# A graph block: VectorE's first chunks among the splits of B, b0 added behind the loop, and comparisons on adjacent 2-byte elements from PSUM

**Profiler page.** How to read it: one execution, slowest core, us unless ns; L and a number is a source line. 1 busy time by engine, 2 the same in 40 slices (tenths; PEclk the granted TensorE clock), 3 DMA queues, 4 the chain that set the end, 5 groups by cost and what they waited for, 6 DMA issues and landing times.

```text
span 1120.6 us, 19927 instructions
## 1 busy us (share of the span) xinstructions
PE 803.1 (72%) x5034; PEld 454.4 (41%) x5038; DVE 905.5 (81%) x2678; ACT 856.9 (76%) x1274; POOL 818.4 (73%) x835
## 2 busy tenths in 40 slices
PE   6505887787687785886867858868778688841597
PEld 6502444444343342443434425434334244420365
DVE  7599888888697896996978869969789699875474
ACT  4653988988599697896987969969879789810375
POOL 5577777777777777777777777777777777774772
PEclk9955998998899898998998989989989799975699
DMA  8619876877688676886886768768768687774353
GB/s 215 175 54 297 241 218 198 236 227 213 173 247 243 198 227 186 253 235 176 250 237 197 226 190 252 231 177 249 221 197 241 189 244 228 219 226 153 94 151 101
DMA packets 80055, 232.02 MB, mean 207 GB/s; under 512 B 19222, under 2 KB 39190, under 8 KB 66775
## 3 DMA queue, kind: packets, MB, share of 16 engines
q1 hardware_dynamic: 53047, 174.44, 49.1%
q0 software_dynamic: 26768, 56.54, 21.5%
q10 hardware_dynamic: 144, 0.13, 0.1%
HBM read 115.40 MB, written 115.65 MB: 206 GB/s over the span
## 4 chain that ended last, share of the span: by engine, by line
POOL 61%; issue 23%; DVE 7%; DMA 4%; PE 4%; ACT 0%; DVEq 0%; POOLq 0%; ACTq 0%; SPq 0%
POOL ring L500 57%; POOL ring L529 4%; DMA ring<-B_rows,src_t 2%; PE pM L722 2%; DVE ring L1116 2%; DVE edges L1029 1%; DVE oh_lo L1065 1%; DVE ring L1128 1%; DVE AB L1019 1%; PE pT L713 1%; DVE AB L1035 1%; DMA X<-x_dram 0%; ACT AB L553 0%; PE pO L873 0%; DVE oh_hi L1072 0%
## 5 line engine op out<-in xcount | busy, mean ns | idle before, releaser
L500 POOL DMA_INDIRECT ring<-B_rows,src_t x760 | 754.1, 992 | 243.0 <-issue 228.0
L790 PE MATMUL pM<-edges,AB 128*128 128x384 bf16 x2352 | 606.0, 341 | 0.0
L790 PE MATMUL pM<-edges,tiles 128*128 128x384 bf16 x1176 | 403.5, 343 | 208.9 <-DVE edges L1055 160.0
L608 ACT ACTIVATE edges<-w_both,tiles 128x384 bf16<-128x384 f32 x840 | 441.3, 601 | 109.3 <-PE pM L790 106.7
L1116 DVE SCALAR_TENSOR_TENSOR ring<-ring,drop 128x128 f32<-128x128 f32 x760 | 259.5, 341 | 97.7 <-DMA ring<-B_rows,src_t 66.6
L611 ACT ACTIVATE edges<-edges,ones 128x1920 bf16<-128x1920 bf16 x168 | 318.4, 1895 | 5.5
L790 PEld LDWEIGHTS pM<-edges,AB 128*128 128x128 bf16 x2352 | 238.8, 102 | 148.9 <-issue 28.0
L1128 DVE SCALAR_TENSOR_TENSOR ring<-ring,keep 128x128 f32<-128x128 f32 x832 | 285.2, 343 | 0.0
L790 PEld LDWEIGHTS pM<-edges,tiles 128*128 128x128 bf16 x1176 | 118.7, 101 | 357.2 <-DVE edges L1055 202.0
L1055 DVE TENSOR_SCALAR edges<-pT,tiles 128x384 bf16<-128x384 f32 x336 | 204.2, 608 | 36.3 <-issue 36.3
L1065 DVE TENSOR_TENSOR oh_lo<-pO,lo_b 128x512 bf16<-128x512 f32 x208 | 141.7, 681 | 19.1 <-PE pH L753 17.8
(11 more groups left out here) (144 smaller groups left out, 386.0 us busy)
## 6 DMA issues: line engine op xcount, KB each, us to landing
run_rows<-ring SPq DMA_DIRECT2D x103, 1024.0 KB, 5.1
ring<-edge_attr_dram SPq DMA_DIRECT2D x104, 448.0 KB
ring<-B_rows,src_t POOLq DMA_INDIRECT x760, 2.7
ring<-edge_attr_dram SPq DMA_DIRECT2D x104, 60.0 KB
X<-x_dram SPq DMA_DIRECT2D x6, 448.0 KB, 6.8
B_rows<-AB SPq DMA_DIRECT2D x6, 448.0 KB, 3.0
out_dram<-ring SPq DMA_DIRECT2D x7, 256.0 KB, 2.9
ring<-edge_attr_dram SPq DMA_DIRECT2D x73, 4.0 KB
```

Of the source, the lines that this page charges most:

```text
L500: pool.indirect_dma_start(gat[:, s, j, :], None, B_rows, bass.IndirectOffsetOnAxis(ap=src_t[:, k0 + j:k0 + j + 1], axis=0)).then_inc(signa ...
L608: ins = act.activation(oh_act[r][:, k, :], names_sb, ACT.Abs, bias=node_neg[:, t:t + 1])
L790: mm = pe.matmul(pGT[q], B_parts[part][:, t, :], hot, start=(t == 0 and part == 0), stop=(t == NT - 1 and part == 2))
```

**Starting point.**

| What | Before |
|---|---|
| Median of three runs | 1120.83 us |
| Profiled execution, and its span | 1122.29 us, 1120.6 us |
| GpSimd (POOL) busy | 818.4 us (73%) |
| VectorE (DVE) busy | 905.5 us (81%) |
| ScalarE (ACT) busy | 856.9 us (76%) |
| TensorE (PE) busy | 803.1 us (72%) |
| The chain that ended last | GpSimd 61%, issue 23%, VectorE 7%, DMA 4%, TensorE 4% |

**Reference program.**

```python
h = relu(layernorm(x))
msg = concat([h[dst], h[src] - h[dst]]) @ W0.T + b0
x = x + relu(segment_max(msg, dst))
h = relu(layernorm(x))
agg = segment_sum(edge_attr, dst)
x = x + (relu(relu(concat([h, agg, u]) @ W1 + b1) @ W2 + b2) @ W3 + b3)
```

**Modification.** The comparisons of VectorE read 2-byte elements in PSUM: `names` become keys (node number plus 8192, as the bits of a bf16), stored to DRAM and loaded back to all partitions for each loop, and copied to PSUM by VectorE; the counting tables are laid out so that adjacent elements are adjacent steps, against constants `low_of` and `high_of` in PSUM. ScalarE reads `names` from SBUF, where a DMA spreads them. TensorE reads the tables with a stride. VectorE's chunks 0 to 2 of the first loop stand among the splits of B, ScalarE scales A behind its splits, and b0 is added to A behind the loop.

```diff
+KEY = 8192
...
+        QUAD = CHUNK // 2
+        oh_lo = sb("oh_lo", [P, SLOTS, 2, P, QUAD], BF16)
+        oh_hi = sb("oh_hi", [P, SLOTS, NT, CHUNK], BF16)
...
-        names_row = sb("names_row", [1, EPICK])
-        names_sb = w0_both[:, 0:EPICK]
+        names_more = sb("names_more", [P, EPICK])
+        names = [names_more[:], w0_both[:, 0:EPICK]]
+        keys_sb = fix[:, 0:EPICK // 2]
...
+        KEYS = EPICK // 2
+        key_words = [pT[:, q, 0:KEYS] for q in range(2)]
+        keys = [w.bitcast(BF16) for w in key_words]
+        low_words = pT[:, 0, KEYS:KEYS + P * QUAD // 2]
+        high_words = pT[:, 1, KEYS:KEYS + NT * CHUNK // 2]
+        low_of = low_words.bitcast(BF16).rearrange("p (n k) -> p n k", k=QUAD)
+        high_of = high_words.bitcast(BF16).rearrange("p (n k) -> p n k", k=CHUNK)
...
+            def of_loop(table, i):
+                return table[(i + 1) * SLOTS - ON_PE:(i + 1) * SLOTS, :].rearrange(
+                    "(a r) e -> a (r e)", a=1).to_broadcast([P, EPICK])
+
             def load_names(i):
+
+                if i == FIRST + 1:
+                    for h in range(2):
+                        sp.wait_ge(a_taken[h], NG)
+                elif i > FIRST + 1:
+                    sp.wait_ge(oh_far, (i - FIRST - 1) * (NT // PERIOD))
+                sp.dma_start(names[i % 2], of_loop(pe_names, i)).then_inc(names_in, 16)
+
+            def load_keys(i):
+
                 if i > FIRST:
-                    sp.wait_ge(names_ready, i - FIRST)
-                sp.dma_start(names_row[:], pe_names[(i + 1) * SLOTS - ON_PE:(i + 1) * SLOTS, :]
-                             .rearrange("(a r) e -> a (r e)", a=1)).then_inc(names_in, 16)
+                    sp.wait_ge(keys_taken, i - FIRST)
+                sp.dma_start(keys_sb.bitcast(BF16), of_loop(pe_keys, i)).then_inc(keys_in, 16)
...
-            for g in peeled(act, NG):
-                for h in range(2):
-                    take_scaled(g, h, a_ready, a_taken, slice(D, 2 * D), pM[:, 2 + h])
...
+            for g in peeled(act, NG):
+                for h in range(2):
+                    take_scaled(g, h, a_ready, a_taken, slice(D, 2 * D), pM[:, 2 + h])
...
-                    ins = act.activation(oh_act[r][:, k, :], names_sb, ACT.Abs, bias=node_neg[:, t:t + 1])
+                    ins = act.activation(oh_act[r][:, k, :], names[q], ACT.Abs, bias=node_neg[:, t:t + 1])
...
-                    mm = pe.matmul(pH[:, 0:NT], oh_lo[:, s, j, :], oh_hi[:, s, j, :], start=False, stop=False,
+                    mm = pe.matmul(pH[:, 0:NT], oh_lo[:, s, j // QUAD, :, j % QUAD], oh_hi[:, s, :, j], start=False, stop=False,
...
-            broadcast_names(FIRST, 0)
...
-            dve.wait_ge(a_taken[0], NG)
-            dve.wait_ge(a_taken[1], NG)
-            dve.tensor_tensor(A, A, pT[:, 1, P:2 * P].rearrange("p (a d) -> p a d", a=1).to_broadcast([P, NT, D]),
-                              ALU.add).then_inc(dve_own, 1)
...
-                dve.tensor_scalar(oh_dve_at(q * (used + 1) + m), names[q], node_col[:, t:t + 1],
+                dve.tensor_scalar(oh_dve_at(q * (used + 1) + m), keys[q], node_key[:, t:t + 1],
                                   None, ALU.is_equal).then_inc(oh_dve_ready, 1)
...
-                    oh_lo[:, s, h * n:(h + 1) * n], iota_f.rearrange("p (a q) -> p a q", a=1).to_broadcast([P, n, P]),
-                    lo_b[:, bass.ds(k0, n)].rearrange("p (k a) -> p k a", a=1).to_broadcast([P, n, P]),
+                    oh_lo[:, s, h], low_of,
+                    lo_b[:, bass.ds(k0, QUAD)].rearrange("p (a k) -> p a k", a=1).to_broadcast([P, P, QUAD]),
                     ALU.is_equal).then_inc(onehots, 1)
...
-                    oh_hi[:, s], iota_f[:, 0:NT].rearrange("p (a q) -> p a q", a=1).to_broadcast([P, CHUNK, NT]),
-                    hi_b[:, bass.ds(k0, CHUNK)].rearrange("p (k a) -> p k a", a=1).to_broadcast([P, CHUNK, NT]),
+                    oh_hi[:, s], high_of,
+                    hi_b[:, bass.ds(k0, CHUNK)].rearrange("p (a k) -> p a k", a=1).to_broadcast([P, NT, CHUNK]),
                     ALU.is_equal).then_inc(onehots, 1)
...
+                        dve.wait_ge(keys_in, (i - FIRST + 2) * 16)
+                        dve.tensor_copy(key_words[1 - q], keys_sb).then_inc(keys_taken, 1)
+                        dve.wait_ge(keys_taken, i - FIRST + 2)
...
+            split_rest(0)
+            chunk(0, 0, 0)
+            for g in range(4):
+                split_rest(g + 1)
+                split3(g)
+            chunk(0, 1, 0)
+            for g in range(4, NG):
+                if g + 1 < NG:
+                    split_rest(g + 1)
+                split3(g)
+            chunk(0, 2, 0)
+            own = b3_parts(own)
+            chunk(0, 3, 0)
+            for i in range(1, 4):
...
+            dve.wait_ge(b0_spread, 1)
+            dve.tensor_tensor(A, A, pT[:, 1, 0:P].rearrange("p (a d) -> p a d", a=1).to_broadcast([P, NT, D]),
+                              ALU.add).then_inc(dve_own, 1)
```

More of the change, by code:

```diff
@@ L21 @@
 F32 = mybir.dt.float32
+I16 = mybir.dt.int16
 BF16 = mybir.dt.bfloat16
@@ L96, in gnn_block @@
         pe_names = nc.dram_tensor("pe_names", (STEPS // CHUNK, P), F32, kind="Internal").ap()
+        pe_keys = nc.dram_tensor("pe_keys", (STEPS // CHUNK, P), BF16, kind="Internal").ap()
         NO_EDGES = P * STEPS
@@ L179, in gnn_block @@
             for m in range(3))
-        oh_lo = sb("oh_lo", [P, SLOTS, CHUNK, P], BF16)
-        oh_hi = sb("oh_hi", [P, SLOTS, CHUNK, NT], BF16)
+        QUAD = CHUNK // 2
+        oh_lo = sb("oh_lo", [P, SLOTS, 2, P, QUAD], BF16)
+        oh_hi = sb("oh_hi", [P, SLOTS, NT, CHUNK], BF16)
         PE_TILES = STEPS // CHUNK
@@ L197, in gnn_block @@
         pe_srcT = spare[0:PE_TILES, PE_TILES:PE_TILES + P]
-        node_col = spare[:, PE_TILES + P:PE_TILES + P + NT]
+        node_key = spare[:, PE_TILES + P:PE_TILES + P + NT]
+        pe_keysT = spare[0:PE_TILES, PE_TILES + P + 2 * NT:PE_TILES + P + 2 * NT + P // 2].bitcast(I16)
         node_neg = spare[:, PE_TILES + P + NT:PE_TILES + P + 2 * NT]
@@ L206, in gnn_block @@
         pO = psum("pO", [P, 512])
-        iota_f = pO[:, 3 * P:4 * P]
+        KEYS = EPICK // 2
[5 more added lines that the diff above has]
+        high_of = high_words.bitcast(BF16).rearrange("p (n k) -> p n k", k=CHUNK)
         pGT = [pM[:, q, 0:EPICK] for q in range(2)]
         pG = [pM[:, 2 + q, 0:EPICK] for q in range(2)]
-        names = [pT[:, q, 0:EPICK] for q in range(2)]
         x_in = [sem(f"x_in{g}") for g in range(NG)]
@@ L263, in gnn_block @@
         names_in = sem("names_in")
-        names_ready = sem("names_ready")
-        names_taken = sem("names_taken")
+        keys_in = sem("keys_in")
+        keys_taken = sem("keys_taken")
         oh_far = sem("oh_far")
@@ L282, in gnn_block @@
         run_turned = sem("run_turned")
+        b0_spread = sem("b0_spread")
+        b3_ready = sem("b3_ready")
         fix_in = sem("fix_in")
@@ L392, in _ @@
                     sp.dma_start(to, what).then_inc(w_in, 16)
-            sp.wait_ge(pe_src_set, 1)
+            sp.wait_ge(pe_src_set, 2)
             sp.dma_start(pe_names, pe_srcT).then_inc(pe_names_out, 16)
+            sp.dma_start(pe_keys, pe_keysT.bitcast(BF16)).then_inc(pe_names_out, 16)
             def load_attr(i, s):
@@ L421, in _ @@
                 load_attr(0, s)
-            sp.wait_ge(pe_names_out, 16)
+            sp.wait_ge(pe_names_out, 32)
             load_names(FIRST)
+            load_keys(FIRST)
             for i in range(LOOPS - 1):
@@ L427, in _ @@
                     load_attr(i + 1, s)
-                if i + FIRST + 1 < LOOPS:
-                    load_names(i + FIRST + 1)
+                    if s == 1 and FIRST < i + 2 < LOOPS:
+                        load_names(i + 2)
+                        load_keys(i + 2)
             for s in range(SLOTS - 1):
@@ L612, in one_hots @@
                                ).then_inc(oh_act_ready, 1)
-            act.wait_ge(node_ready, 2)
+            act.wait_ge(node_ready, 1)
             act.wait_ge(parts_ready, NG)
+            act.wait_ge(b3_ready, 1)
             for i, q in pe_loops(act):
-                act.wait_ge(names_ready, i - FIRST + 1)
-                act.activation(names_sb, names[q], ACT.Copy).then_inc(names_taken, 1)
-                act.wait_ge(names_taken, i - FIRST + 1)
+                act.wait_ge(names_in, (i - FIRST) * 16 + 16)
                 for p in range(NT // PERIOD):
@@ L735, in _ @@
             pe.transpose(pO[0:PE_TILES, P:2 * P], pe_src, ident[:]).then_inc(pe_src_turned, 1)
+            pe.wait_ge(diag_ready, 1)
+            pe.matmul(pT[:, 1, 0:P], ones[:], diag[:], start=True, stop=True).then_inc(thr_ready, 1)
+            pe.wait_ge(w_in, 16 * 10)
+            pe.wait_ge(pe_src_set, 2)
+            pe.matmul(pO[:, 256:257], w1[:, 2, :], u_col[:], start=True, stop=True).then_inc(u_ready, 1)
             for g in range(NG):
@@ L738, in _ @@
```

(71 more changed lines are left out.)

**Estimate beforehand.** The prediction took GpSimd to bound the loop, with VectorE's lateness costing it almost nothing in the steady state. Its terms, 2.2 + 0.5 + 4 = 6.7 us off 1120.8, gave 1114 us, range 1104 to 1121.

**Outcome.** The kernel now needs 0.59% more time.

The changed kernel is slower: 1128.59 us in the median of 11 runs (1125.7 to 1130.66) against 1121.44 us of the kernel before in 11 runs (1119.03 to 1127.73). The ratio is 1.0059, with a 95% interval of 1.0046 to 1.0071.

A forecast was written before the change was run, and what follows sets the result against it.

The forecast's parts named there:

- the gathers' term: GpSimd's gathers in the loop: with VectorE less busy, a tenth of their 38 us disturbance, 4 us, comes back.
- The start: Ahead of the first chunk: with chunks among the splits, GpSimd's 33rd gather no longer waits 2.53 us; about 2.2 us go.
- The end: Behind the last gather: shortening comparisons of 681 and 555 ns takes 0.5 us off the path to the end.
- The comparisons: VectorE's comparisons, 404 us in all, fall by nearly half; 0.5 us of it lies on the path to the end.
- The additional loads: Extra loads of names and keys have half a loop of slack and cost nothing.
- The way to the other side: In the loop, 2-byte comparisons disturb GpSimd: 0.48 us on one gather in twenty, 18 us, time 1139 us; chance of slower 0.10.

**Why the prediction was wrong: the sign of the gathers' term.**

The prediction was 1114 us, 6.7 us faster, from three terms; 1128.59 us was measured, 7.2 us slower than before.

**The main cause** is GpSimd's gathers, which VectorE's shorter comparison with the keys made longer. They took 754.1 us before and 761.9 and 764.8 us in two profiled executions after; less 760 times an undisturbed 0.945 us, the disturbance, put at 38 us, grew from 36 to 44 and 47 us. With that one comparison lengthened again, from 410 to 647 ns, and everything else of the change kept, the gathers took 752.7 us and the kernel 1117.24 us, 11 us less. With the comparison kept in its adjacent 2-byte form but cut into three pieces that together take about as long as before, the kernel took 1118.00 us, where the changed kernel on the same chip took 1127.76 us. So its time is what counts, not its form. Both edits left the counting comparisons short; whether the comparison with the keys alone, with the counting comparisons as before, would have cost as much was not run.

**The step that failed** was: "With VectorE less busy I estimate that a tenth of it, 4 us, comes back." It took the disturbance to shrink with VectorE's busy time. VectorE's busy time did fall, from 905.5 to 778.1 us, and the disturbance grew. What disturbs is not the comparisons but the running-maximum and running-sum steps, which read two tensors from SBUF and whose number did not change. A gather that starts outside such a step takes 0.945 us to within 0.02 us in both kernels, whatever comparison runs beside it. Of the half that start inside one, 202 before and 187 after take longer, by up to 0.22 us for one step and up to 0.48 us where the step behind it holds them too. In six profiled executions of these kernels, maximum steps that take their row from PSUM lengthened none of 27 gathers that started 0.06 to 0.18 us into them, those with both tensors in SBUF 386 of 426. The Trainium skill has the rule, on the page "SBUF — State Buffer", section "Who interferes with whom": VectorE instructions with two SBUF inputs contend with GpSimd instructions that read SBUF, those with at most one do not (outside modes that use both ports). These traces agree, with at most 0.02 us on the gathers that meet only comparisons, which take at most one tensor from SBUF. The page does not say whether a gather counts as such a GpSimd instruction; the lengthened ones show it here.

What counts is therefore where a gather's start falls among VectorE's steps, and that can lock. A gather that waits for both steps from near their start takes 1.40 us and has its successor start 1.70 us after it. In the changed kernel about half of the comparisons with the keys (158 of 321) also stand 1.6 to 1.8 us apart, mostly 1.70 us (two pairs of steps, one comparison with the keys and one for the counting), so the successor meets the same place again. Of 62 long gathers, those of over 1.16 us, 19 follow directly on another; before, with mostly 2.17 or 2.05 us between the comparisons with the keys, none of 26 does; with the comparison lengthened (1.90 us) or cut in three (1.95 us), none of 31. The shorter counting comparisons have a part in the 1.70 us: with them alone short the distance is 1.90 us. That the match of the two distances makes the hits repeat is read from these timelines; no run moved the distance and nothing else. The 19 repeats are worth 8.2 us in the trace, 19 times some 0.43 us. The other 62 - 19 - 26 = 17 additional long gathers are first ones: that the shorter comparison also makes first hits more frequent is what is counted, why it does is not shown. The timelines show one difference: of the gathers that start 0.1 us or more into a maximum step behind a comparison with the keys, 26 waited for both steps after the change, and none before.

**The start**, put at 2.2 us, was right: the wait of 2.53 us of the 33rd gather for the slot of VectorE's first chunk is gone, and no gather waits for VectorE. With the new order alone, and the old comparisons, the kernel is 2.3 us faster than before (0.9973, 0.9958 to 0.9987). Adding b0 fits behind the loop as forecast: it ends 3.54 us before its sums are wanted.

**The end**, the counting comparisons behind the last gather, was put at 0.5 us and measured 1.07 us, from 7.75 to 6.68 us between the last gather and the transfer behind it. With the new order and the old comparisons it was 8.13 us, and with the whole change but the comparison with the keys long again 6.72 us: the gain comes neither from the order nor from the keys.

**The comparisons** were to fall by nearly half; they fell from 404 to 261 us, by 35%. For each element the three saved 0.516, 0.516 and 0.518 ns (608 - 410 ns over 384, 681 - 417 over 512, 555 - 352 over 392). The Trainium skill, "PSUM — Partial Sum Buffer", section "Specifications (TRN2)", gives 0.52 ns an element against 1.04 where VectorE sends 2-byte elements two at a time, which needs them next to each other in the output and in every tensor input. These traces agree. The 143 us are off the path that sets the end; VectorE's waits ahead of the maximum steps grew from 97.7 to 270.6 us.

**The additional loads** of names and keys were said to cost nothing, and the runs with the longer comparison, which carry all of them, bear that out: they are faster than the kernel before.

**The way to the other side** that was named, 18 us because the 2-byte comparisons disturb GpSimd, had the right victim and the wrong culprit: it laid the 1.42 us gathers to the comparison itself, and the comparison cut in three pieces of the same form cleared it.

**What to carry to other kernels.**

Where one engine's instructions of fixed length (here a gather every 1.25 us) meet another engine's repeating steps on something they share, making the second engine faster can cost the first: read which instruction of the second the lengthened ones start in, and compare the repeat distance of that place with the lengthened instruction's own period. An engine's busy time says nothing on this; the number of lengthened instructions, and how many follow on one another, does. And a change of several parts is worth splitting: here the order gave 2.3 us, and making one shortened comparison of the three long again took 11 us off the changed kernel.

**What the runs showed of the hardware.**

Comparisons on 2-byte elements from PSUM that step by 8 bytes took 1298 ns for 512 elements and those that step by 16 bytes 1901 ns for 392, that is 2.5 and 4.8 ns an element, while the comparison with the keys, stepping by 4 bytes, took 647 ns for 384 elements, 1.7 ns with its fixed part. Their adjacent forms took 417, 352 and 410 ns. Whether the reads from PSUM or the writes to SBUF are slow was not taken apart, and in the first two the order of the second input, from SBUF, changed as well. TensorE's reads of the counting tables with such steps cost less: its mean matmul there rose from 188 to 269 ns and the weight load from 98 to 117 ns, off the path that sets the end.
